# A sort beside 50 products: the bias as one bf16 product, and 20 tiles of h instead of 30 ahead of the first cross-lane level

## The chip, the cores and the metric

One Trainium2 chip, one core of it (core 0). The metric is the device time of one execution in microseconds, the median of the runs. A profiled execution gives the trace that is read here.

## The reference

`x` is 6250 x 256 (f32), `src` and `dst` are 100000 integers each below 6250. Cut to what matters:

```python
neighbors = x[dst]                                   # adjacency = stack([src, dst]); edge_trg = dst
repr = relu(neighbors @ fc_w + fc_b)                 # fc_w 256x256, fc_b 256
agg = segment_max(repr, src, num_segments=6250)      # edge_src = src
agg = maximum(agg, 0)
y = concat([x, agg], axis=1) @ weights_matrix        # 512x256
out = layernorm(x + y)                               # over the last axis, eps 1e-5
```

The bias `fc_b` is drawn with a spread of 0.1 and is not zero.

## The kernel before, in words

**What it computes, in stages.** Each row of `h = relu(x @ fc_w + fc_b)` is computed once per node and stored in DRAM (`h_rows`), as 50 tiles of 125 rows, in ten groups of `HG` = 5. Beside it VectorE sorts the 100000 edges by (src, dst): a bitonic merge sort over 128 lanes x 1024 keys. Then 782 rounds follow: in each, GpSimd gathers 128 rows of h by an indirect DMA (L364), and VectorE does one step of a segmented running maximum (L895); SP stores the running maxima in a table. Under the rounds TensorE counts edges per node with one-hot products (L512) and computes the base product `x @ (W1 + I)` tile by tile. At the end a tail gathers each node's maximum, multiplies it by the second half of the weights, adds the base and normalises.

**The sort.** Levels `k` = 1 to 10 stay inside a row: VectorE alone, `exchange` (a minimum, L699, and a maximum, L700). Levels 11 to 17 compare across lanes. For each, ScalarE multiplies the keys of a half by a sign (L596), TensorE transposes them to PSUM (L464), ScalarE copies the upper partners to SBUF (L600), VectorE does the cross-lane steps on the transposed keys, TensorE turns them back (L475), ScalarE copies a half (L603), and VectorE goes on in the row (L774, L775, then L699, L700). Half 1 goes first, so that one half's way through ScalarE and TensorE is beside VectorE's work on the other.

**The tiles of h.** One tile is `turn` (two transposes of x, L388), ScalarE's copy of it to SBUF (L417), `product` (two f32 products with fc_w, L406, and one more that adds the bias, L407: a row of ones as weights, the bias row as the moving operand, 1 row deep, f32) and ScalarE's relu (L432). Two slots of PSUM alternate. Each engine's program has its own fixed order. TensorE and ScalarE first do `LOOPED` groups (`LOOPED` = 6, so 30 tiles): two outright and the others in a loop; then come levels 11 to 17, and behind the transposes of each stand `PER_LEVEL` = 3 further tiles (`level_tiles`; two in level 17). `PER_LEVEL` is worked out from `LOOPED`: the tiles left over, divided by seven levels and rounded up. TensorE takes a level's transposes only after it has done all tiles that stand before them, and ScalarE a level's sign product only after all relus before it.

**Loads.** SP issues them in order: src, dst, all constants (`cst`: identity, a triangle, iota, signs, one column of row numbers, ones), the first group of x, fc_w, the two halves of wm, the bias, the second group of x. GpSimd waits for the constants and all four weight loads, adds the identity to the first half of wm (L352), sets `eps` (L353) and increments `s_wcat`, for which TensorE waits at its start (L453). VectorE waits for the constants ahead of its first signed keys (L695). ScalarE puts iota into PSUM at the start (L584).

**Next to the change.** SP stores each finished group of h and loads x two groups ahead (L282 to L290). GpSimd starts the rounds when all of h is stored (L356) and ScalarE has staged the first neighbour numbers (L360, L608), which VectorE decodes from the sorted keys (L800).

Of the kernel before, what the change touches and what calls it, by code (L numbers as in the profile page):

```python
# [18 lines left out]
ALU = mybir.AluOpType  # L19
ACT = mybir.ActivationFunctionType  # L20
F32 = mybir.dt.float32
# [3 lines left out]
P = 128  # L25
D = 256
# [28 lines left out]
HG = 5  # L55
GROUPS = NT // HG
AHEAD = NT - 2 * BODIES
LOOPED = 6
PER_LEVEL = -(-(NT - LOOPED * HG) // (LOGN - LOGW))
NORM_AFTER = [[], [], [0], [1, 2], [3, 4]]  # L60
EPS = 1e-5


C_ID, C_TRI, C_IOTA, C_SIGN, C_ROW, C_ONE = 0, P, 2 * P, 3 * P, 3 * P + 8, 4 * P
# [3 lines left out]
def build(nc, x, src, dst, fc_w, fc_b, wm, consts, out):  # L68
    assert NP * NT == NODES and AHEAD >= 2 and NP * EC == EDGES and 2 * HR * BODIES == ROUNDS and EC <= W
    ctx = ExitStack()  # L70
    with ctx:  # L71
        def sb(name, shape, dt):
            return ctx.enter_context(nc.sbuf_tensor(name, shape, dt))
# [4 lines left out]
        def sem(name):  # L78
            return ctx.enter_context(nc.semaphore(name))
# [9 lines left out]
        cst = sb("cst", [P, C_ALL], F32)  # L89
        w_cat = sb("w_cat", [P, DC, 2 * D], F32)  # L90
        w2 = sb("w2", [P, DC, D], F32)
        bias = sb("bias", [1, D], F32)
        x_again = sb("x_again", [P, 2, D], F32)
        xt = sb("xt", [P, 2, DC, P], F32)
        ring = sb("ring", [P, 2 * HR, D], F32)
# [67 lines left out]
        s_src = sem("src_loaded")  # L163
        s_dst = sem("dst_loaded")
        s_consts = sem("consts_loaded")
        s_weights = sem("weights_loaded")
        s_x = [sem(f"x_loaded_{s}") for s in range(2)]
        s_wcat = sem("w_cat_ready")
        s_xt_t = sem("x_transposed")
# [92 lines left out]
        @block.sync  # L262
        def _(sp):
            sp.dma_start(src_in[0:NP, :], src.rearrange("(p c) -> p c", c=EC)).then_inc(s_src, 16)
            sp.dma_start(dst_in[0:NP, :], dst.rearrange("(p c) -> p c", c=EC)).then_inc(s_dst, 16)
            sp.dma_start(cst[:, :], consts).then_inc(s_consts, 16)

            def load_x(g):
                for part in PARTS:
                    sp.dma_start(xg[g % 2][part, :, :], x_tiles[part, g * HG:(g + 1) * HG, :]).then_inc(s_x[g % 2], 16)  # L270

            load_x(0)
            sp.dma_start(w_cat[:, :, 0:D], fc_w.rearrange("(c p) n -> p c n", c=DC)).then_inc(s_weights, 16)
            sp.dma_start(w_cat[:, :, D:2 * D], wm[0:D, :].rearrange("(c p) n -> p c n", c=DC)).then_inc(s_weights, 16)
            sp.dma_start(w2[:, :, :], wm[D:2 * D, :].rearrange("(c p) n -> p c n", c=DC)).then_inc(s_weights, 16)
            sp.dma_start(bias[:, :], fc_b.rearrange("(a n) -> a n", a=1)).then_inc(s_weights, 16)
            load_x(1)

            sp.wait_ge(s_acc, 1)
            for h in range(2):  # L280
                sp.dma_start(table[ZERO_ROW:ZERO_ROW + 1, h * P:(h + 1) * P], state[0:1, h * P:(h + 1) * P]).then_inc(s_tab[h], 16)
            for g in range(GROUPS):  # L282

                sp.wait_ge(s_h, 2 + HG * (g + 1))
                for part in PARTS:
                    sp.dma_start(h_tiles[part, g * HG:(g + 1) * HG, :], hg[g % 2][part, :, :]).then_inc(s_h_st[g % 2], 16)
                if g + 2 < GROUPS:

                    sp.wait_ge(s_xt_t, HG * (g + 1))
                    load_x(g + 2)  # L290

            def load_x_again(n, slot):
                sp.dma_start(x_again[0:NP, slot, :], x_rows[:, bass.ds(n * D, D)]).then_inc(s_x_again[slot], 16)

            for n in range(2):
                load_x_again(n, n)

            for h in (1, 0):
                sp.wait_ge(s_run[h], run_end[LOGN])
                sp.dma_start(keys_dram.rearrange("(p c) -> p c", c=W)[:, half(h)], keys[held[LOGN]][:, half(h)]).then_inc(s_keys_st, 16)  # L300
            sp.wait_ge(s_keys_st, 32)
            chunks = keys_dram[BELOW - 1:BELOW - 1 + P * ROUNDS].rearrange("(p c) -> p c", c=ROUNDS)

            sp.dma_start(srt[:, 0:2 * HR + 1], chunks[:, 0:2 * HR + 1]).then_inc(s_srt_start, 16)
            sp.dma_start(srt[:, 2 * HR + 1:ROUNDS], chunks[:, 2 * HR + 1:]).then_inc(s_srt, 16)
            ends = keys_dram[BELOW - 1 + ROUNDS:BELOW - 1 + ROUNDS + P * ROUNDS].rearrange("(p c) -> p c", c=ROUNDS)
            sp.dma_start(srt[:, ROUNDS:ROUNDS + 1], ends[:, 0:1], allow_slow_non_contiguous=True).then_inc(s_srt, 16)
            for n in range(2, AHEAD):

                sp.wait_ge(s_b_turned, n - 1)  # L310
                load_x_again(n, n % 2)

            with sp.Fori(0, BODIES) as i:
                for h in range(2):

                    sp.wait_ge(s_b_turned, AHEAD + 2 * i + h - 1)
                    load_x_again(AHEAD + 2 * i + h, h)
                    for rounds in GROUPS_OF_ROUNDS:
                        a, e = rounds.start, rounds.stop
                        stored = s_tab[h] if e < HR else s_tab_end[h]  # L320
                        sp.wait_ge(s_acc, 1 + 2 * HR * i + HR * h + e)
                        sp.dma_start(table_rounds[:, bass.ds(2 * HR * i + HR * h + a, e - a), :],
                                     runmax[:, h * HR + a:h * HR + e, :]).then_inc(stored, 16)

            sp.wait_ge(s_fix, FIX_DONE)
            sp.dma_start(table[FIX0:FIX0 + P, :], fix_rows).then_inc(s_fix_st, 16)

            def store(g):
                for part in PARTS:
                    sp.dma_start(out_rows[part, bass.ds(g * HG * D, HG * D)],  # L330
                                 base[part, bass.ds(g * HG * D, HG * D)]).then_inc(s_out, 16)

            with sp.Fori(0, GROUPS - 1) as g:

                sp.wait_ge(s_norm, g * HG + HG)
                store(g)

            sp.wait_ge(s_last, HG - 2)
            sp.wait_ge(s_norm, NT - HG + 2)
            store(GROUPS - 1)  # L340
            sp.wait_ge(s_out, 32 * GROUPS)
            for s in range(2):
                sp.wait_ge(s_h_st[s], 32 * (GROUPS // 2))

        @block.gpsimd
        def _(pool):

            pool.wait_ge(s_consts, 16)
            pool.wait_ge(s_weights, 64)
            for c in range(DC):  # L350
                diag = w_cat[:, c, D + c * P:D + (c + 1) * P]
                pool.tensor_tensor(diag, diag, ident, ALU.add)  # L352
# [38 lines left out]
        def h_products(pe, tiles):  # L391
            def turn(g, s, j):
                slot = (s * HG + j) % 2
                if j == 0:
                    pe.wait_ge(s_x[s], 16 * (g - s) + 32)

                pe.wait_ge(s_xt_c, g * HG + j + 1)
                turn_x(pe, xg[s][:, j, :], slot).then_inc(s_xt_t, 1)

            def product(g, s, j):  # L400
                slot = (s * HG + j) % 2

                pe.wait_ge(s_xt_c, g * HG + j + 3)
                pe.wait_ge(s_h, g * HG + j + 1)
                for c in range(DC):
                    pe.matmul(mm_ps[0:NP, slot, 0:D], xt[:, slot, c, 0:NP], w_cat[:, c, 0:D], start=(c == 0), stop=False)  # L406
                pe.matmul(mm_ps[0:NP, slot, 0:D], ones[0:1, 0:NP], bias[0:1, :], start=False, stop=True).then_inc(s_mm, 1)  # L407

            turn(*tiles[0])
            for n, tile in enumerate(tiles):  # L410
                if n + 1 < len(tiles):
                    turn(*tiles[n + 1])
                product(*tile)
# [36 lines left out]

        @block.tensor
        def _(pe):
            pe.wait_ge(s_wcat, 1)  # L453
            for s in range(2):
                h_products(pe, group_tiles(s, s))
            with pe.Fori(1, LOOPED // 2) as b:
# [2 lines left out]
            for k in range(LOGW + 1, LOGN + 1):  # L459
# [8 lines left out]
                for b in (4, 5, 6, 7, 0, 1, 2, 3):  # L468
# [6 lines left out]
                    ins = pe.transpose(turned_back(b), keys[turned_held(k)][:, b * P:(b + 1) * P], ident)  # L475
                    if b in (7, 1, 3):
                        ins.then_inc(s_tr, 1)
                h_products(pe, level_tiles(k))


            def turn_base(n, slot):
# [13 lines left out]


            pe.wait_ge(s_h, 2 + NT)
            for n in range(AHEAD):
                turn_base(n, n % 2)
                product_base(n, n % 2)  # L500


            pe.wait_ge(s_fix, 1)
            pe.matmul(wrow_ps, ones, w_diag[:, :], start=True, stop=True).then_inc(s_zt, 1)

# [71 lines left out]
        def _(act):  # L577
# [2 lines left out]
            act.sem_inc(s_b_copied, 2)  # L580
            act.sem_inc(s_base, 2)
            act.sem_inc(s_at_c, 2)
            act.wait_ge(s_consts, 16)
            act.copy(iota_ps, cst[:, C_IOTA:C_IOTA + P]).then_inc(s_iota, 1)  # L584
            for s in range(2):
                h_evacuate(act, group_tiles(s, s))
            with act.Fori(1, LOOPED // 2) as b:
# [2 lines left out]
            for k in range(LOGW + 1, LOGN + 1):  # L590
# [10 lines left out]
                             pairs(tp[:, half(h)], 1 << (k - LOGW - 1))[1]).then_inc(s_up, 1)  # L601
                act.wait_ge(s_tr, level_base(k, 5) + 3)
                act.copy(upper_half, bp[:, half(1)]).then_inc(s_up, 1)  # L603
                h_evacuate(act, level_tiles(k))


            def stage_neighbours(h, t):
# [69 lines left out]
        def _(dve):  # L677
# [13 lines left out]
            dve.wait_ge(s_dst, 16)  # L691
            dve.tensor_tensor(key_bits[0:NP, 0:EC], key_bits[0:NP, 0:EC], dst_in[0:NP, :], ALU.bitwise_or).then_inc(s_sort, 1)
            dve.wait_ge(s_sort, 3)
            dve.wait_ge(s_consts, 16)
            dve.tensor_scalar(keys[0][:, 0:EC], keys[1][:, 0:EC], cst[:, C_SIGN:C_SIGN + 1], None, ALU.mult).then_inc(s_sort, 1)  # L695


# [138 lines left out]
            def node_rows():  # L836
                link = linked(s_cnt)

                dve.wait_ge(s_hot_free, 2 + 2 * BODIES)
                link(dve.tensor_copy(cnt, cnt_ps))  # L840
                link(dve.tensor_tensor_scan(incl, ones[:, 0:NT], cnt, 0.0, ALU.mult, ALU.add))
# [19 lines left out]
                link(dve.tensor_tensor(node_at[:, :], last, t_b, ALU.add))  # L861


            dve.wait_ge(s_iota, 1)
            dve.wait_ge(s_same, 2)
            def one_hots(i, h):
# [144 lines left out]
```

## Time and profile before

| | us |
|---|---|
| median of 3 runs | 1366.04 |
| lowest, highest | 1363.19, 1366.04 |
| the profiled execution | 1362.6 |
| its span, first to last instruction | 1360.0 |

Busy shares of the span, from the page: TensorE 438.0 us (32%), its weight loads 270.3, VectorE 799.2 (59%), ScalarE 156.2 (11%), GpSimd 804.9 (59%). The page cuts the span into 40 slices of 34 us:

```profile
PE   4999774432111121211212121121212112121296
DVE  6921999965555555555545555555554555556466
ACT  1222222110000000000000000000000000000056
POOL 0000000067777777777777777777777777777574
PEclk9999997665555555555555555555555555555599
```

PE is TensorE, DVE VectorE, ACT ScalarE, POOL GpSimd. Each digit is the busy share of a slice in tenths, 9 being 90% or more; PEclk is the TensorE clock that was granted, in tenths of full speed. The first eight slices are the sort and h, the last two or three the tail, and what lies between are the rounds. VectorE's third and fourth digits, 2 and 1, are the slices from 68 to 136 us. Busy shares are averages over a slice; which wait ends last has to be read from the timeline of the stage.

### The profile page before, as it was taken

How to read it: one execution, taken by the hardware profiler on the slowest of the kernel's cores; microseconds unless marked ns; L12 is line 12 of the kernel's file. 1: busy time of each engine (PE TensorE's matmuls, PEld its weight loads, DVE VectorE, ACT ScalarE, POOL GpSimd, SP SyncE). 2: the span in 40 equal slices, each digit the busy share in tenths (PEclk: the TensorE clock that was granted, in tenths of full speed). 3: DMA queues.
4: the chain of work that ended last, by engine and by line, in shares of the span. 5: the costliest groups of instructions: out<-in, count | busy, mean ns of one | idle time of the engine just before them, and what ended most of it. 6: DMA issues, size and time to landing. Idle time of an engine off the chain costs nothing. (4 is left out here: it accounts for less than half of the span.)

```text
span 1360.0 us, 10213 instructions
## 1 busy us (share of the span) xinstructions
PE 438.0 (32%) x1903; PEld 270.3 (20%) x1903; DVE 799.2 (59%) x1639; ACT 156.2 (11%) x451; POOL 804.9 (59%) x840
## 2 busy tenths in 40 slices
PE   4999774432111121211212121121212112121296
PEld 2555443221011010100101010110101001010175
DVE  6921999965555555555545555555554555556466
ACT  1222222110000000000000000000000000000056
POOL 0000000067777777777777777777777777777574
PEclk9999997665555555555555555555555555555599
DMA  3222110056666666666666666666666666666456
GB/s 94 76 76 75 38 38 19 26 166 209 221 197 222 219 202 229 198 223 206 207 224 209 217 198 222 212 205 224 205 219 202 220 210 202 227 207 216 152 161 197
DMA packets 79706, 240.50 MB, mean 177 GB/s; under 512 B 17821, under 2 KB 24970, under 8 KB 79690
## 3 DMA queue, kind: packets, MB, share of 16 engines
q0 software_dynamic: 39984, 109.24, 28.8%
q1 hardware_dynamic: 39706, 131.09, 26.2%
q8 instruction: 5, 0.08, 0.0%
q14 instruction: 11, 0.09, 0.0%
HBM read 124.30 MB, written 115.95 MB: 177 GB/s over the span
## 5 line engine op out<-in xcount | busy, mean ns | idle before, releaser
L364 POOL DMA_INDIRECT ring<-h_rows,nbr_now x782 | 755.2, 966 | 498.3 <-ACT nbr_now L608 260.4
L895 DVE SCALAR_TENSOR_TENSOR runmax<-runmax,same_now,ring 128x256 f32<-128x256 f32 x782 | 381.3, 488 | 441.0 <-DMA ring<-h_rows,nbr_now 419.4
L512 PE MATMUL tp<-hot_i,hot_p 128*128 128x50 bf16 x782 | 40.9, 218 | 717.2 <-DVE hot_i L872 717.2
L512 PEld LDWEIGHTS tp<-hot_i,hot_p 128*128 128x128 bf16 x782 | 34.8, 119 | 749.3 <-DVE hot_i L872 749.3
L870 DVE TENSOR_TENSOR hot_p<-bp,node_p 128x2176 bf16<-128x2176 f32 x46 | 111.4, 2421 | 4.9 <-issue 4.3
L492 PE MATMUL mm_ps<-w_cat,xt 128*125 128x256 f32 x200 | 102.8, 667 | 23.0 <-ACT xt L417 23.0
L699 DVE TENSOR_TENSOR ring<-ring 128x256 f32<-128x256 f32 (+5 forms) x238 | 106.7, 448 | 3.5
L700 DVE TENSOR_TENSOR ring<-ring 128x256 f32<-128x256 f32 (+5 forms) x238 | 106.1, 446 | 0.0
L417 ACT COPY xt<-xt_ps 128x250 f32<-128x250 f32 x150 | 55.2, 369 | 360.8 <-PE xt_ps L388 313.5
L406 PE MATMUL mm_ps<-w_cat,xt 128*125 128x256 f32 x200 | 94.7, 624 | 0.7 <-ACT xt L417 0.2
L608 ACT COPY nbr_now<-nbr 128x17 int32 (+1 forms) x46 | 9.4, 206 | 541.3 <-DVE runmax L895 540.7
L492 PEld LDWEIGHTS mm_ps<-w_cat,xt 128*125 128x125 f32 x200 | 57.6, 319 | 52.0 <-ACT xt L417 42.5
L406 PEld LDWEIGHTS mm_ps<-w_cat,xt 128*125 128x125 f32 x200 | 56.4, 311 | 22.1 <-issue 7.5
L382 POOL DMA_INDIRECT ring<-running_max,node_at x50 | 47.3, 946 | 19.8 <-issue 10.7
L407 PE MATMUL mm_ps<-bias,cst 1*125 1x256 f32 x100 | 56.5, 662 | 0.0
L388 PE MATMUL xt_ps<-cst,x_again 125*128 125x125 f32 x100 | 33.6, 439 | 63.1 <-DMA x_again<-in_x 57.7
L872 DVE TENSOR_TENSOR hot_i<-bp,node_i 128x850 bf16<-128x850 f32 x46 | 47.5, 1034 | 0.0
L699 DVE TENSOR_TENSOR ring<-tp,ring 128x256 f32<-128x256 f32 (+1 forms) x15 | 6.1, 406 | 52.5 <-ACT ring L600 52.5
L388 PE MATMUL xt_ps<-cst,runmax 125*128 125x125 f32 x100 | 29.7, 425 | 19.0 <-POOL eps L353 19.0
L432 ACT ACTIVATE runmax<-mm_ps 125x256 f32<-125x256 f32 x50 | 19.2, 384 | 124.1 <-PE mm_ps L407 124.1
L617 ACT COPY base<-mm_ps 125x256 f32 (+1 forms) x50 | 18.6, 372 | 111.4 <-PE mm_ps L492 111.4
L388 PEld LDWEIGHTS xt_ps<-cst,x_again 125*128 125x128 f32 x100 | 15.0, 207 | 70.9 <-issue 62.9
(109 smaller groups left out, 372.3 us busy)
## 6 DMA issues: line engine op xcount, KB each, us to landing
running_max<-runmax SPq DMA_DIRECT2D x92, 640.0 KB
running_max<-runmax SPq DMA_DIRECT2D x46, 512.0 KB
running_max<-runmax SPq DMA_DIRECT2D x46, 384.0 KB, 3.2
ring<-h_rows,nbr_now POOLq DMA_INDIRECT x782, 3.1
x_again<-in_x SPq DMA_DIRECT2D x50, 125.0 KB
runmax<-in_x SPq DMA_DIRECT2D x10, 560.0 KB
h_rows<-runmax SPq DMA_DIRECT2D x10, 560.0 KB
out_y<-base SPq DMA_DIRECT2D x10, 560.0 KB
```

The costliest lines, as they stand in the source:

```text
L364: pool.indirect_dma_start(ring[:, h * HR + r, :], None, h_dram, bass.IndirectOffsetOnAxis(ap=nbr_now[:, h, r:r + 1], axis=0)).then_inc(s_r ...
L388: ins = pe.transpose(xt_ps[:, slot, c * P:c * P + NP], rows[0:NP, c * P:(c + 1) * P], ident[0:NP, 0:NP])
L406: pe.matmul(mm_ps[0:NP, slot, 0:D], xt[:, slot, c, 0:NP], w_cat[:, c, 0:D], start=(c == 0), stop=False)
L407: pe.matmul(mm_ps[0:NP, slot, 0:D], ones[0:1, 0:NP], bias[0:1, :], start=False, stop=True).then_inc(s_mm, 1)
L417: act.copy(xt[:, slot, :, 0:NP], xt_ps[:, slot, 0:D].rearrange("p (c n) -> p c n", c=DC)[:, :, 0:NP]).then_inc(copied, 1)
L492: ins = pe.matmul(mm_ps[0:NP, slot, 0:D], xt[:, slot, c, 0:NP], w_cat[:, c, D:2 * D], start=(c == 0), stop=(c == DC - 1))
L512: ins = pe.matmul(cnt_ps, hot_p[:, h, r, :], hot_i[:, h, r, :], start=False, stop=False, skip_group_check=True)
L699: dve.tensor_tensor(out_low, low, high, ALU.min)
L700: return dve.tensor_tensor(out_high, low, high, ALU.max)
L870: dve.tensor_tensor(hot_p[:, h, :, :], iota_ps.unsqueeze(1).to_broadcast([P, HR, P]), node_p[:, bass.ds(t0, HR)].unsqueeze(2).to_broadcast ...
L872: dve.tensor_tensor(hot_i[:, h, :, :], iota_ps[:, 0:NT].unsqueeze(1).to_broadcast([P, HR, NT]), node_i[:, bass.ds(t0, HR)].unsqueeze(2).to ...
L895: dve.scalar_tensor_tensor(out=runmax[:, slot, :], in0=runmax[:, slot - 1 if slot else 2 * HR - 1, :], scalar=same_now[:, h, r:r + 1], in1 ...
```

## The change

- `LOOPED` goes from 6 to 4, so 20 tiles stand ahead of level 11. `PER_LEVEL` becomes 5, and levels 11 to 16 hold one group each; level 17 holds none.
- The bias enters h by one bf16 product. Three bf16 parts of the f32 bias (each the rounding of what the ones before left over) lie in rows 0, 32 and 64 of a 96-row tile that is zero elsewhere; the weights are 96 rows of ones in bf16. GpSimd makes the parts: three memsets, five instructions on 96 x 256, each behind the one before, and three one-row copies.
- SP loads only the sign and row columns of the constants and the identity at first, then the bias row three times (behind GpSimd's memset of its tile), fc_w, two groups of x, the rest of the weights and the rest of the constants.
- TensorE's start waits for the identity, fc_w and the bias parts. The wait for `s_wcat` goes ahead of the base tiles. VectorE's L695 waits for the sign columns alone.
- The iota copy into PSUM goes from ScalarE's start to VectorE, ahead of the rounds.

```diff
-LOOPED = 6
+LOOPED = 4
+BIAS_ROWS = (0, 32, 64)
+BIAS_K = 96
...
-            sp.dma_start(cst[:, :], consts).then_inc(s_consts, 16)
+            sp.dma_start(cst[:, C_SIGN:C_ROW + 1], consts[:, C_SIGN:C_ROW + 1]).then_inc(s_sign, 16)
+            sp.dma_start(cst[:, C_ID:C_ID + P], consts[:, C_ID:C_ID + P]).then_inc(s_ident, 16)
...
+            sp.wait_ge(s_bias_zero, 1)
+            for row in BIAS_ROWS:
+                sp.dma_start(bias[row:row + 1, :], fc_b.rearrange("(a n) -> a n", a=1)).then_inc(s_bias_ld, 16)
+            sp.dma_start(w_cat[:, :, 0:D], fc_w.rearrange("(c p) n -> p c n", c=DC)).then_inc(s_fcw, 16)
             load_x(0)
-            sp.dma_start(w_cat[:, :, 0:D], fc_w.rearrange("(c p) n -> p c n", c=DC)).then_inc(s_weights, 16)
+            load_x(1)
             sp.dma_start(w_cat[:, :, D:2 * D], wm[0:D, :].rearrange("(c p) n -> p c n", c=DC)).then_inc(s_weights, 16)
             sp.dma_start(w2[:, :, :], wm[D:2 * D, :].rearrange("(c p) n -> p c n", c=DC)).then_inc(s_weights, 16)
-            sp.dma_start(bias[:, :], fc_b.rearrange("(a n) -> a n", a=1)).then_inc(s_weights, 16)
-            load_x(1)
+            sp.dma_start(cst[:, C_TRI:C_SIGN], consts[:, C_TRI:C_SIGN]).then_inc(s_consts, 16)
+            sp.dma_start(cst[:, C_ONE:C_ONE + P], consts[:, C_ONE:C_ONE + P]).then_inc(s_consts, 16)
...
-            pool.wait_ge(s_consts, 16)
-            pool.wait_ge(s_weights, 64)
+            pool.memset(bias[:, :], 0.0).then_inc(s_bias_zero, 1)
+            pool.memset(bias_parts[:, :], 0.0).then_inc(s_bias_step, 1)
+            pool.memset(ones_b[:, :], 1.0).then_inc(s_bias_step, 1)
+            pool.wait_ge(s_bias_ld, 16 * len(BIAS_ROWS))
+            pool.tensor_copy(bias_head[:, :], bias[:, :]).then_inc(s_bias_step, 1)
+            pool.wait_ge(s_bias_step, 3)
+            pool.tensor_tensor(bias_rest[:, :], bias[:, :], bias_head[:, :], ALU.subtract).then_inc(s_bias_step, 1)
+            pool.wait_ge(s_bias_step, 4)
+            pool.tensor_copy(bias_next[:, :], bias_rest[:, :]).then_inc(s_bias_step, 1)
+            pool.wait_ge(s_bias_step, 5)
+            pool.tensor_tensor(bias_rest[:, :], bias_rest[:, :], bias_next[:, :], ALU.subtract).then_inc(s_bias_step, 1)
+            pool.wait_ge(s_bias_step, 6)
+            pool.tensor_copy(bias_last[:, :], bias_rest[:, :]).then_inc(s_bias_step, 1)
+            pool.wait_ge(s_bias_step, 7)
+            for n, part in enumerate((bias_head, bias_next, bias_last)):
+                row = BIAS_ROWS[n]
+                pool.tensor_copy(bias_parts[row:row + 1, :], part[row:row + 1, :]).then_inc(s_bias, 1)
+                pool.wait_ge(s_bias, n + 1)
+
+            pool.wait_ge(s_ident, 16)
+            pool.wait_ge(s_weights, 32)
...
-                pe.matmul(mm_ps[0:NP, slot, 0:D], ones[0:1, 0:NP], bias[0:1, :], start=False, stop=True).then_inc(s_mm, 1)
+                pe.matmul(mm_ps[0:NP, slot, 0:D], ones_b[:, :], bias_parts[:, :], start=False, stop=True).then_inc(s_mm, 1)
...
-            pe.wait_ge(s_wcat, 1)
+            pe.wait_ge(s_ident, 16)
+            pe.wait_ge(s_fcw, 16)
+            pe.wait_ge(s_bias, len(BIAS_ROWS))
...
             pe.wait_ge(s_h, 2 + NT)
+            pe.wait_ge(s_wcat, 1)
...
+            pe.wait_ge(s_consts, 32)
             pe.wait_ge(s_fix, 1)
...
-            act.wait_ge(s_consts, 16)
-            act.copy(iota_ps, cst[:, C_IOTA:C_IOTA + P]).then_inc(s_iota, 1)
...
-            dve.wait_ge(s_consts, 16)
+            dve.wait_ge(s_sign, 16)
...
+            dve.wait_ge(s_consts, 32)
+            dve.tensor_copy(iota_ps, cst[:, C_IOTA:C_IOTA + P]).then_inc(s_iota, 1)
```

## Rows read from the trace of the kernel before

**Rows 1.** Waits, 0 to 290 us: waiter <- releaser: us in total, times, longest us.

```profile
POOL ring L364 <- ACT nbr_now L608: 260.4, 1, 260.4
DVE ring L699 <- ACT ring L600: 52.5, 3, 50.6
```

**Rows 2.** Costliest groups of the page: busy us, mean ns, idle before.

```profile
L364 POOL DMA_INDIRECT ring<-h_rows,nbr_now x782 | 755.2, 966 | 498.3 <-ACT nbr_now L608 260.4
```

**Rows 3.** Timeline of DVE: start us, us, instruction, [idle before <-releaser].

```profile
76.71 0.42 DVE L700 TENSOR_TENSOR ring<-ring 128x256 f32<-128x256 f32 x1
...
128.49 0.43 DVE L699 TENSOR_TENSOR ring<-tp,ring 128x256 f32<-128x256 f32 x1 [50.56 <-ACT ring L600]
...
145.77 0.42 DVE L699 TENSOR_TENSOR ring<-tp,ring 128x256 f32<-128x256 f32 x1
...
148.03 0.42 DVE L699 TENSOR_TENSOR ring<-tp,ring 128x256 f32<-128x256 f32 x1 [0.71 <-ACT ring L600]
```

**Rows 4.** Timeline of ACT, end of the looped tiles and of level 11's.

```profile
126.31 0.90 ACT L596 ACTIVATE ring<-ring,cst 128x256 f32<-128x256 f32 x2
...
142.86 0.38 ACT L432 ACTIVATE runmax<-mm_ps 125x256 f32<-125x256 f32 x1 [2.76 <-PE mm_ps L407]
143.58 0.91 ACT L596 ACTIVATE ring<-ring,cst 128x256 f32<-128x256 f32 x2 [0.34 <-DVE ring L700]
```

**Rows 5.** Timeline of PE, end of the looped tiles and level 11's.

```profile
124.78 1.21 PE L407 MATMUL mm_ps<-bias,cst 1*125 1x256 f32 x2
...
131.93 1.04 PE L388 MATMUL xt_ps<-cst,runmax 125*128 125x125 f32 x4
...
141.61 1.21 PE L407 MATMUL mm_ps<-bias,cst 1*125 1x256 f32 x2
```

**Rows 6.** Timeline of all engines, 13 to 27 us.

```profile
13.79 0.64 DVE L695 TENSOR_SCALAR ring<-ring,cst 128x800 f32<-128x800 f32 x1 [0.30 <-DMA cst<-in_consts]
...
17.71 1.19 POOL L352 TENSOR_TENSOR w_cat<-w_cat,cst 128x128 f32<-128x128 f32 x2 [17.26 <-DMA bias<-in_fc_b]
17.75 0.84 DVE L699 TENSOR_TENSOR ring<-ring 128x400 f32<-128x400 f32 x1
...
18.99 1.09 PE L388 MATMUL xt_ps<-cst,runmax 125*128 125x125 f32 x4 [18.99 <-POOL eps L353]
19.37 0.58 DVE L699 TENSOR_TENSOR ring<-ring 128x400 f32<-128x400 f32 x1
...
20.13 2.07 PE L406 MATMUL mm_ps<-w_cat,xt 128*125 128x256 f32 x4
...
22.13 1.21 PE L407 MATMUL mm_ps<-bias,cst 1*125 1x256 f32 x2
...
25.59 1.21 PE L407 MATMUL mm_ps<-bias,cst 1*125 1x256 f32 x2
...
26.73 0.68 PE L388 MATMUL xt_ps<-cst,runmax 125*128 125x125 f32 x2
```

**Rows 7.** Timeline of PE in levels 15 and 16.

```profile
210.45 1.89 PE L475 MATMUL bp<-cst,ring 128*128 128x128 f32 x6 [4.38 <-DVE ring L700]
...
215.51 0.69 PE L407 MATMUL mm_ps<-bias,cst 1*125 1x256 f32 x2
216.13 0.43 PE L388 MATMUL xt_ps<-cst,runmax 125*128 125x125 f32 x2
216.40 1.03 PE L406 MATMUL mm_ps<-w_cat,xt 128*125 128x256 f32 x4
217.36 0.69 PE L407 MATMUL mm_ps<-bias,cst 1*125 1x256 f32 x2
...
237.07 2.07 PE L406 MATMUL mm_ps<-w_cat,xt 128*125 128x256 f32 x4
```

**Rows 8.** Windows of PE: stretch, length, busy (instructions), granted clock, DMA share, GB/s.

```profile
236.00:238.00 2.00, 1.96 (x7) 0.50 0.00 0
```

**Rows 9.** Timeline of PE, the first bf16 products.

```profile
294.35 0.89 PE L512 MATMUL tp<-hot_i,hot_p 128*128 128x50 bf16 x17 [4.38 <-DVE hot_i L872]
```

More of the change, by code:

```diff
@@ L91, in build @@
         w2 = sb("w2", [P, DC, D], F32)
-        bias = sb("bias", [1, D], F32)
+        bias = sb("bias", [BIAS_K, D], F32)
+        bias_head = sb("bias_head", [BIAS_K, D], BF16)
+        bias_rest = sb("bias_rest", [BIAS_K, D], F32)
+        bias_next = sb("bias_next", [BIAS_K, D], BF16)
+        bias_last = sb("bias_last", [BIAS_K, D], BF16)
+        bias_parts = sb("bias_parts", [BIAS_K, D], BF16)
+        ones_b = sb("ones_b", [BIAS_K, NP], BF16)
         x_again = sb("x_again", [P, 2, D], F32)
@@ L165, in build @@
         s_consts = sem("consts_loaded")
+        s_sign = sem("signs_loaded")
+        s_ident = sem("identity_loaded")
+        s_fcw = sem("fc_weights_loaded")
         s_weights = sem("weights_loaded")
+        s_bias_zero = sem("bias_rows_cleared")
+        s_bias_ld = sem("bias_rows_loaded")
+        s_bias_step = sem("bias_steps")
+        s_bias = sem("bias_parts_ready")
         s_x = [sem(f"x_loaded_{s}") for s in range(2)]
@@ L477, in _ @@
                         ins.then_inc(s_tr, 1)
-                h_products(pe, level_tiles(k))
+                if level_tiles(k):
+                    h_products(pe, level_tiles(k))
             def turn_base(n, slot):
@@ L603, in _ @@
                 act.copy(upper_half, bp[:, half(1)]).then_inc(s_up, 1)
-                h_evacuate(act, level_tiles(k))
+                if level_tiles(k):
+                    h_evacuate(act, level_tiles(k))
             def stage_neighbours(h, t):
@@ L861, in node_rows @@
                 link(dve.tensor_tensor(node_at[:, :], last, t_b, ALU.add))
+            dve.wait_ge(s_consts, 32)
+            dve.tensor_copy(iota_ps, cst[:, C_IOTA:C_IOTA + P]).then_inc(s_iota, 1)
             dve.wait_ge(s_iota, 1)
```

## The prediction, written before the changed kernel ran

> **What bounds the kernel now.** The page's slices show three stages: some 270 us with VectorE and TensorE busy and GpSimd at rest (the sort, and h), about a thousand of GpSimd's gathers, and a tail on TensorE. The waits of the first 290 us come next [rows 1]. GpSimd's long one is not its own fault: its first gather waits 260.4 us, to 279.3, for ScalarE's staged neighbours, which come from the finished sort. Then 782 gathers run one after another, 966 ns each, with 0.30 between [rows 2], so the kernel ends a fixed time after the sort, and every microsecond taken out ahead of the first gather is one of the whole. The other row is the find: VectorE, which does the sort, stands still once for 50.6 us, for ScalarE's `upper` copy.
>
> The timelines show why. VectorE ends the last in-row step of level 10 for half 1 at 76.71 + 0.42 = 77.13 us; its first cross-lane step comes at 128.49 [rows 3]. That step needs ScalarE's sign product, TensorE's transposes and ScalarE's copy, and ScalarE starts the sign product only at 126.31, behind its last relu of the 30 looped tiles [rows 4], which waits for TensorE's last L407 (124.78 + 1.14 = 125.92) [rows 5]. So ahead of level 11 TensorE is the bound, from 18.99 on, where GpSimd's `eps` released it [rows 6]. Six groups of five tiles take 125.92 - 18.99 = 106.93 us, 17.82 each. A tile takes 25.59 - 22.13 = 3.46, and of that the two passes of the one-row f32 bias product 26.73 - 25.59 = 1.14 [rows 6].
>
> In the levels it is different. TensorE starts its three tiles at 131.93 and is through at 141.61 + 1.14 = 142.75 [rows 5]; ScalarE's last relu ends at 143.24, and the next sign product starts at 143.58, released by VectorE [rows 4]. The three tiles take 10.82 us and just fit, with 0.34 to spare. VectorE takes up the transposed half at 145.77 without a gap before it [rows 3], so a later sign product would delay the sort by as much.
>
> **The clock of TensorE.** The four L406 passes at 20.13 take 2.07 us [rows 6], as those at 237.07 [rows 7] in a stretch granted 0.50 [rows 8], and those at 216.40 take 1.03 [rows 7]. So the work up to some 215 us ran at the lower level, 1.2 GHz, though the page grants it 0.9 and more: that is the record ahead of its first change. For 100 us TensorE worked without a gap and never rose; 1.14 of each 3.46 us was the one-row product. It rose right after a stretch from 210.45 to 215.51 that held transposes and L406, and no L407 [rows 7]. I read this so: work with the one-row product in it does not raise the clock here, the same work without it does.
>
> **The change, part by part.** *The wait removed.* With 20 tiles ahead TensorE needs four groups of 17.82 - 5 x (1.14 - b) = 12.12 + 5b us, where b is the new product's time. No row shows a 96-row bf16 product over 256 columns. Nearest: 17 bf16 products of 50 columns take 0.89 us [rows 9], 52 ns each, which by columns is 0.27 for 256. Lower end: an L388 pass of 125 f32 columns at the upper level, (216.40 - 216.13) / 2 = 0.14 [rows 7]. Upper end: 1.14, no gain at all. I take 0.3, next to the bf16 row. Four groups then take 54.5 us at 1.2 GHz. By the Trainium skill's page TensorE: Matmul & The Clock Gate (sections Back-to-back issue gap and LDWEIGHTS) 256 columns and a load of 125 come to 0.32 us, an estimate from that page's figures; four groups would take 54.9.
>
> *TensorE's start.* It waits no longer for `s_wcat` but for identity, fc_w and the bias parts. GpSimd's eight bias instructions stand one behind the other: at L352's 0.6 us (128 elements) to 1.2 (twice as many) they take 5 to 10 us [rows 6], behind a bias that was last of its queue, had landed when L352 started at 17.71, and now goes ahead of x. I put the start at 19, between 13 and 23. Tile 20 is evacuated at 19 + 54.5 + 0.5 = 74.0, ahead of VectorE's 77.13: VectorE becomes the bound. The sign product starts at 77.16, and with 128.49 - 126.31 = 2.18 us from it to the step [rows 3, 4] the step starts at 79.34. **Gain 128.49 - 79.34 = 49.15 us.** The cover is 3.1 us thick at 1.2 GHz; what TensorE is later than that, VectorE waits.
>
> *Levels 11 to 16 get five tiles, level 17 none.* At 1.2 GHz five tiles take 10.82 + 2 x 3.46 - 5 x (1.14 - b) = 12.04 + 5b = 13.54 us, and 0.49 to the end of the relu: 14.03, where the sign product was due 143.58 - 131.93 = 11.65 after their start [rows 4, 5]. That is 2.38 us late in each of six levels, **14.3** in all. At the upper level a tile takes 217.36 - 215.51 = 1.85 us [rows 7], a factor 0.535. If the clock rises some 4 us into the burst, as it did from 210.45 (2.1 us of transposes, then 3.0 of tiles), the remaining 9.5 us of it take 5.1, and the relu ends at 141.5, 2 us early. A rise anywhere in the first 8 us of the burst hides it. Nothing in the burst is like what held the clock. I take 0 for the levels, with 14.3 as the other end. Where the clock is still high at the next transposes, the 0.71 us wait at 148.03 [rows 3] shrinks, and others like it: 0 to 3 gained, I take 1.0.
>
> *The split loads.* VectorE's L695 waited 0.30 us for all constants [rows 6] and now for nine columns of them; the landing of dst ahead of it may move by 1 either way. I take 0.3 gained. *GpSimd beside the sort.* While L352 ran twice in 1.19 us, VectorE's L699 took 0.84 us where the next took 0.58 [rows 6]: 0.26 lost for one GpSimd instruction. Eight more cost 2.1 if all fall into the sort and 0 if they are over when it starts at 14.4; I take 1.0. The Trainium skill's SBUF — State Buffer (section Who interferes with whom) says that a VectorE `tensor_tensor` with both inputs in SBUF and a GpSimd instruction that reads SBUF shut each other out for a whole instruction. By that all of the 5 to 10 us could be lost, and the sum would be 4 to 9 higher; the row shows less than half of GpSimd's time lost.
>
> *At no cost.* SP's new wait is for one GpSimd memset at the start, and what stands behind it (bias, fc_w, x, wm) is needed later than TensorE's start or by it, and is in that term. The iota copy goes from ScalarE to VectorE behind the decode; the first one-hots were counted at 294.35 [rows 9], 15 us after the first gather, and VectorE's step is half of a gather's time (488 ns, `runmax` on the page), so it catches up; without this cover it would cost its own 0.3. The `w_cat` sums only have to be there for the base tiles. Base tiles 0 and 1 move into level 17, behind its transposes, where the two h tiles were.
>
> **Sum**, against the profiled execution's 1362.6 us (span 1360.0 and 2.6 around it): -49.15 + 0 - 1.0 - 0.3 + 1.0 = -49.5, so 1313.1. The profiled run lies 3.4 below the median of 1366.04 and 0.6 below the lowest; I put the changed kernel's median 2 above the sum, **1315 us**.
>
> **Rivals.** *The clock stays low in the levels* (0.19). Against it: the rise from 210.45. For it: there is one such rise ahead of the gathers in these rows, and transposes fill part of each tile. Then the levels cost 14.3 and the 1.0 is not gained: 1328.4, median 1330. The Trainium skill's TensorE: Matmul & The Clock Gate (section Part 4: PE-mode transpose) says that transposes do not bring the upper level, which would favour this rival; the stretch before the rise was transposes for more than half.
>
> *The bias chain is the new wait* (0.06). If its steps take 2 us each and TensorE starts at 30, tile 20 is evacuated at 85.0 at the lower level, 7.9 after 77.13, on top of the first rival: 1336, median 1338. With a risen clock the 54.5 are 29.2, and it is hidden again.
>
> *The new product is no cheaper, and the clock stays low* (0.02): slower. At b = 1.14 four groups take 71.3 us, the sign product starts at 90.8 and the gain shrinks to 35.5; each level is 17.74 + 0.49 - 11.65 = 6.58 late, 39.5 in six. Net +4.0, and 0.7 for the start: 1367.3, median 1369. The balance turns at a b of about 1.05. For it: no row shows this form. Against: the bf16 row.
>
> *The change does not do what it says* (0.01): another wait of the same length holds VectorE at level 11. The trace shows none near it.
>
> **How the numbers follow.** The forecast has 0.72; its own range is 1309 to 1322 (dst's landing, GpSimd beside the sort, 0 to 3 in the levels, one or two levels without a rise). The first rival stretches it to 1332; some 0.15 stays outside. 0.2%, 2.7 us, is what a measurement of this kernel can tell from no change: faster by more 0.97, within it 0.01, slower 0.02.
>
> **What would show it.** L699's long idle shrinks from 50.56 to about 1.4 us. TensorE's pitch falls to 2.6 us a tile at the lower level or near 1.4 at the upper, and a change of the grant is recorded inside the first 77 us. ScalarE's sign product is released by VectorE in levels 12 to 17; where it comes right behind a relu, the first rival is right. The first gather moves from 279.3 to 230, and the time from it to the end stays. I am wrong if gathers get slower, or if TensorE waits for bias parts past 23 us.

## The result, and the profile after

The changed kernel takes 1314.28 us in the median of 4 runs (1313.66 to 1315.22), against 1366.04 (1363.19 to 1366.80). The ratio is 0.9625, with a 95% interval of 0.9609 to 0.9642. The profiled execution took 1313.66 us, its span is 1311.8; before they were 1362.6 and 1360.0.

The waits of the first 240 us, which answer to [rows 1] (waiter <- releaser: us in total, times, longest):

```profile
POOL ring L404 <- ACT nbr_now L652: 208.8, 1, 208.8
...
DVE ring L743 <- ACT ring L643: 2.2, 2, 1.5
```

VectorE's 50.6 us are gone, and GpSimd's wait is shorter by 51.6. VectorE's timeline, which answers to [rows 3] (start us, us, instruction, [idle before <- releaser]):

```profile
77.97 0.42 DVE L743 TENSOR_TENSOR ring<-tp,ring 128x256 f32<-128x256 f32 x1
...
80.23 0.29 DVE L743 TENSOR_TENSOR ring<-tp,ring 128x128 f32<-128x128 f32 x1 [1.50 <-ACT ring L643]
...
97.78 0.43 DVE L743 TENSOR_TENSOR ring<-tp,ring 128x256 f32<-128x256 f32 x1 [0.71 <-ACT ring L643]
```

The first cross-lane step comes at 77.97 with no idle before it, where it came at 128.49. ScalarE's timeline, which answers to [rows 4]:

```profile
75.78 0.91 ACT L639 ACTIVATE ring<-ring,cst 128x256 f32<-128x256 f32 x2 [27.32 <-DVE ring L744]
...
109.11 0.39 ACT L472 ACTIVATE runmax<-mm_ps 125x256 f32<-125x256 f32 x1 [0.59 <-PE mm_ps L447]
111.67 0.91 ACT L639 ACTIVATE ring<-ring,cst 128x256 f32<-128x256 f32 x2 [2.17 <-DVE ring L744]
```

ScalarE now waits 27.3 us for VectorE ahead of level 11. Ahead of level 13 it waits 2.17 us for it, after five relus where there were three: the tiles of the levels are hidden. The timeline of TensorE shows why; it answers to [rows 5 to 7]:

```profile
21.32 0.42 PE L447 MATMUL mm_ps<-bias_parts,ones_b 96*125 96x256 bf16 x1
21.53 0.62 PE L428 MATMUL xt_ps<-cst,runmax 125*128 125x125 f32 x2
...
23.66 0.28 PE L447 MATMUL mm_ps<-bias_parts,ones_b 96*125 96x256 bf16 x1
...
24.85 0.27 PE L447 MATMUL mm_ps<-bias_parts,ones_b 96*125 96x256 bf16 x1
...
47.77 0.27 PE L447 MATMUL mm_ps<-bias_parts,ones_b 96*125 96x256 bf16 x1
76.34 1.12 PE L506 MATMUL tp<-cst,ring 128*128 128x128 f32 x4 [28.30 <-ACT ring L639]
...
82.77 2.07 PE L446 MATMUL mm_ps<-w_cat,xt 128*125 128x256 f32 x4
...
85.19 1.03 PE L446 MATMUL mm_ps<-w_cat,xt 128*125 128x256 f32 x4
```

TensorE started at 18.34. The first two tiles are 23.66 - 21.32 = 2.34 us apart, the next two 24.85 - 23.66 = 1.19: the clock rose from 1.2 to 2.4 GHz some 5 us after the start, and tile 20 is done at 48. In level 11 the four L446 passes take 2.07 us, the next four 1.03: the clock fell while TensorE stood idle for 28 us, and rose again within the burst. The windows give the grant once it is recorded (stretch, length, busy of PE, PEld, DVE, ACT, POOL, grant, DMA share, GB/s):

```profile
60.00:70.00 10.00, 0.00 (x0) 0.00 (x0) 9.76 (x23) 0.00 (x0) 0.00 (x0) 0.50 0.00 0
...
80.00:100.00 20.00, 13.52 (x58) 9.82 (x57) 17.95 (x55) 7.33 (x19) 0.00 (x0) 0.67 0.22 65
```

Where the 48.94 us between the two profiled executions went:

| stretch | before | after | difference |
|---|---|---|---|
| start to first cross-lane step | 128.49 | 77.97 | -50.52 |
| from there to the first gather | 279.31 - 128.49 = 150.82 | 228.96 - 77.97 = 150.99 | +0.17 |
| first gather to the end of the span | 1080.69 | 1082.84 | +2.15 |
| around the span | 2.6 | 1.86 | -0.74 |

The third line is scatter: in the profiles of the eleven runs below, whose edits change nothing after the first gather, that stretch is between 1080.1 and 1085.1 us.

### The profile page after: what moved, and what is told of

It reads as the page before. It is cut to its first block and busy times, and to the rows that moved or that the text cites. A ratio compares the mean times of both kernels' runs of the same rounds, so it can differ in the third digit from the quotient of the medians.

```text
span 1311.8 us, 10084 instructions
## 1 busy us (share of the span) xinstructions
PE 344.6 (26%) x1853; PEld 234.9 (18%) x1853; DVE 800.9 (61%) x1640; ACT 153.3 (12%) x450; POOL 809.9 (62%) x851
## 5 line engine op out<-in xcount | busy, mean ns | idle before, releaser
L535 PE MATMUL mm_ps<-w_cat,xt 128*125 128x256 f32 x200 | 103.5, 672 | 23.0 <-ACT xt L457 23.0
L535 PEld LDWEIGHTS mm_ps<-w_cat,xt 128*125 128x125 f32 x200 | 57.8, 320 | 52.0 <-ACT xt L457 42.5
L446 PE MATMUL mm_ps<-w_cat,xt 128*125 128x256 f32 x200 | 60.2, 431 | 1.1 <-ACT xt L457 0.8
L446 PEld LDWEIGHTS mm_ps<-w_cat,xt 128*125 128x125 f32 x200 | 38.4, 214 | 9.5 <-ACT xt L457 4.5
L506 PE MATMUL tp<-cst,ring 128*128 128x128 f32 x56 | 15.6, 432 | 60.9 <-ACT ring L639 60.9
L428 PE MATMUL xt_ps<-cst,runmax 125*128 125x125 f32 x100 | 21.6, 324 | 19.3 <-POOL bias_parts L385 18.3
L694 ACT ACTIVATE base<-base,shift,rstd (+1 forms) x47 | 25.8, 593 | 0.0
L591 PE MATMUL xt_ps<-cst,ring 128*128 128x128 f32 x100 | 20.6, 289 | 15.8 <-issue 8.6
```

The lines of the kernel that those rows point to most:

```text
L428: ins = pe.transpose(xt_ps[:, slot, c * P:c * P + NP], rows[0:NP, c * P:(c + 1) * P], ident[0:NP, 0:NP])
L535: ins = pe.matmul(mm_ps[0:NP, slot, 0:D], xt[:, slot, c, 0:NP], w_cat[:, c, D:2 * D], start=(c == 0), stop=(c == DC - 1))
```

## Experiments

Two questions stood at the start. Does the gain come from moving ten tiles behind the levels, or from the clock? And if from the clock, what held it down: the one-row depth of the old bias product, its length, or f32?

**1. The tiles alone.**

```diff
 (kernel before)
-LOOPED = 6
+LOOPED = 4
```

> The kernel before with LOOPED = 4 alone: 20 tiles ahead and five in each of levels 11 to 16, the one-row f32 bias product and the old loads kept. Theory (the one-row product keeps TensorE at 1.2 GHz): four groups of 17.8 us from 18.99 end at 90.3, the first cross-lane step comes at 93 instead of 128.5 (35.5 us gained), and each level is 6.6 us late, 26 us if levels 15 and 16 rise as they did before, 39.5 if none does: 1357 to 1370, nearly all of it given back. Rival (the gain comes from moving ten tiles out of the way, whatever the product): about 1314.

Measured: 1346.37 us (1341.23 to 1347.76), ratio 0.9848 (0.9820 to 0.9877). Neither range held it. VectorE's timeline of this kernel:

```profile
92.97 0.42 DVE L701 TENSOR_TENSOR ring<-tp,ring 128x256 f32<-128x256 f32 x1 [14.83 <-ACT ring L601]
...
154.20 0.42 DVE L701 TENSOR_TENSOR ring<-tp,ring 128x256 f32<-128x256 f32 x1 [6.43 <-ACT ring L601]
...
181.60 0.42 DVE L701 TENSOR_TENSOR ring<-tp,ring 128x256 f32<-128x256 f32 x1 [6.31 <-ACT ring L601]
...
233.56 0.42 DVE L701 TENSOR_TENSOR ring<-tp,ring 128x256 f32<-128x256 f32 x1 [6.43 <-ACT ring L601]
```

and the first L407 of level 12, where the clock rose, and of level 13, where it did not:

```profile
117.83 0.77 PE L407 MATMUL mm_ps<-bias,cst 1*125 1x256 f32 x2
...
136.97 1.21 PE L407 MATMUL mm_ps<-bias,cst 1*125 1x256 f32 x2
```

The first cross-lane step comes 35.52 us earlier, as reckoned. After it three levels of six are late by 6.3 to 6.4 us each, where 6.58 had been reckoned. In the other three (levels 11, 12 and 15) the clock rose, before the first L407 of the level was through; I had let it rise in two levels at most. 35.5 less three times 6.4 is 16.3, and the first gather is 16 us earlier. So moving tiles gains a good third of the whole, and rather more than half of its own 35 us is given back in levels where the clock stays low.

**2. The bias product alone, 30 tiles ahead.**

```diff
 (changed kernel)
-LOOPED = 4
+LOOPED = 6
```

> The changed kernel with LOOPED = 6, so 30 tiles ahead as before, with the bf16 product and the split loads. Theory: the clock rises in the looped tiles, a group takes about 7 us, tile 30 is done near 62 us, ahead of VectorE, and the time is that of the changed kernel, 1313 to 1316. Rival (the ten tiles moved are the gain): TensorE is late again at level 11; at 1.2 GHz six groups of 13.5 us end at 100: 1338.

Measured: 1314.59 us (1312.16 to 1316.39), ratio 0.9630 (0.9608 to 0.9651). Tile 30 starts its last product at 63.29, and ScalarE then waits 13.0 us for VectorE. With the new product the move of ten tiles is worth nothing.

**3. The old product, made deep with zeros.**

```diff
 (kernel before)
-        bias = sb("bias", [1, D], F32)
+        bias = sb("bias", [96, D], F32)
...
+            sp.wait_ge(s_bias_zero, 1)
-            sp.dma_start(bias[:, :], fc_b...)
+            sp.dma_start(bias[0:1, :], fc_b...)
...
+            pool.memset(bias[:, :], 0.0).then_inc(s_bias_zero, 1)
...
-                pe.matmul(..., ones[0:1, 0:NP], bias[0:1, :], ...)
+                pe.matmul(..., ones[0:96, 0:NP], bias[:, :], ...)
```

> The kernel before with the f32 bias product made 96 rows deep (95 of them zeros in the bias tile), 30 tiles ahead, nothing else changed: two f32 passes as long as before. If the depth of one row held the clock down: it rises some microseconds after 19 us, tiles take 1.85 us, tile 30 is done near 78 us and the first cross-lane step comes at about 80 instead of 128.5: 1315 to 1319. If it was the length of the f32 product or f32 itself: still 1.2 GHz and 3.46 us a tile, 1366, no change.

Measured: 1314.38 us (1312.23 to 1315.63), ratio 0.9619 (0.9599 to 0.9638). Loads, tiles ahead, type and number of passes are those of the kernel before; 95 rows of the moving operand are zeros, and the weights are 96 rows of ones instead of one. TensorE's timeline:

```profile
22.27 1.06 PE L410 MATMUL mm_ps<-bias,cst 96*125 96x256 f32 x2
23.12 0.62 PE L391 MATMUL xt_ps<-cst,runmax 125*128 125x125 f32 x2
...
24.95 0.60 PE L410 MATMUL mm_ps<-bias,cst 96*125 96x256 f32 x2
...
26.46 0.60 PE L410 MATMUL mm_ps<-bias,cst 96*125 96x256 f32 x2
```

A tile takes 26.46 - 24.95 = 1.51 us where it took 3.46. The clock rose within the second tile. So it was not f32: making the product deep is enough, with rows of zeros. Weights and moving operand became deeper together, and which of the two counts is not shown. The deep product is also the shorter one at 1.2 GHz, 23.12 - 22.27 = 0.85 us against 1.14 [rows 6].

**4. One-row products in bf16: one, and three.** The first run cuts the changed kernel's product to one row (the two smaller parts of the bias are left out); the second adds all three parts, each by a one-row product.

```diff
 (changed kernel, first run)
-                pe.matmul(..., ones_b[:, :], bias_parts[:, :], ...)
+                pe.matmul(..., ones_b[0:1, :], bias_parts[0:1, :], ...)
 (changed kernel, second run)
-                pe.matmul(..., ones_b[:, :], bias_parts[:, :], ...)
+                for part in (bias_head, bias_next, bias_last):
+                    ins = pe.matmul(..., ones_b[0:1, :], part[0:1, :], ...)
```

> The changed kernel with the bias product cut to its first row (1 row deep, bf16, 256 columns): the bias is added only as rounded to bf16, the two other parts are left out of the product. If a one-row product as such holds the clock down: no rise in the looped tiles, five tiles at 1.2 GHz are 2.4 us late in each of six levels, about 1328. If it held the clock by the share of the time that it took (1.14 of 3.46 us, now some 0.3 of 2.6): the clock rises as in the changed kernel, 1313 to 1316.

> The changed kernel with the same three bf16 parts added by three one-row products instead of one of 96 rows: some 1.2 us of each tile at 1.2 GHz is one-row work again, in bf16. Theory (one-row work holds the clock down when it takes a good part of the time, whatever the type): no rise in the looped tiles, 20 tiles end near 90 us, some levels are 6 to 7 us late as in the run with the tiles alone: 1335 to 1355. Rival (f32 in one row is what held it, bf16 does not): the clock rises, 1314 to 1316.

Measured: with one 1314.44 us (1313.48 to 1315.52), ratio 0.9627 (0.9609 to 0.9645). With three 1333.6 us (1330.57 to 1341.92), ratio 0.9794 (0.9764 to 0.9824), just under the stretch expected. TensorE with one:

```profile
22.64 0.47 PE L447 MATMUL mm_ps<-bias_parts,ones_b 1*125 1x256 bf16 x1
23.04 0.68 PE L428 MATMUL xt_ps<-cst,runmax 125*128 125x125 f32 x2
...
25.14 0.32 PE L447 MATMUL mm_ps<-bias_parts,ones_b 1*125 1x256 bf16 x1
...
26.62 0.32 PE L447 MATMUL mm_ps<-bias_parts,ones_b 1*125 1x256 bf16 x1
```

and with three:

```profile
25.03 0.47 PE L448 MATMUL mm_ps<-bias_head,ones_b 1*125 1x256 bf16 x1
25.30 0.41 PE L448 MATMUL mm_ps<-bias_next,ones_b 1*125 1x256 bf16 x1
25.51 0.41 PE L448 MATMUL mm_ps<-bias_last,ones_b 1*125 1x256 bf16 x1
25.86 0.68 PE L428 MATMUL xt_ps<-cst,runmax 125*128 125x125 f32 x2
...
28.17 0.47 PE L448 MATMUL mm_ps<-bias_head,ones_b 1*125 1x256 bf16 x1
```

With one, the tiles close up to 26.62 - 25.14 = 1.48 us; with three they keep 28.17 - 25.03 = 3.14 to the end of the looped tiles at 84 us. So bf16 is held down as f32 was, and a one-row product as such does not hold the clock: three of them in each tile do, one does not. VectorE with three waits 8.24 us at level 11 and 4.85 us in each of two later levels. The formula of the forecast, with 25.86 - 25.03 = 0.83 us for b, gives 12.04 + 5 x 0.83 + 0.49 - 11.65 = 5.03.

One-row products differ in another thing: their weights are loaded late. With one of them, the weight load starts only together with the product, at 22.64, after 0.65 us without a load; in experiment 3 the load for L410 starts at 21.85, 0.42 us ahead of its product. This wait is not what holds the clock: both runs of this experiment have it as they come to L447 or L448 (0.65 us at 22.64, 0.66 at 25.03), and the clock stays low only with three.

**5. Eight more GpSimd instructions beside the sort,** each behind the one before.

```diff
 (changed kernel)
+            for n in range(8):
+                pool.tensor_tensor(spare[:, :], bias[:, :], bias_rest[:, :], ALU.add)   # or: tensor_copy(spare, bias)
```

> The changed kernel with eight more GpSimd additions of 96x256 f32 (two inputs in SBUF, result not used) between the bias parts and the w_cat sums, so beside VectorE's sort. If GpSimd and VectorE shut each other out for whole instructions: 8 x 0.88 us = 7.0 later, 1321. If each costs what a subtraction cost in the changed kernel's trace (an exchange step 0.92 instead of 0.57): 8 x 0.35 = 2.8, 1317.

> The changed kernel with eight more GpSimd copies of 96x256 f32 (one input) in the same place. If copies shut VectorE out for their whole length: 8 x 0.6 us = 5 later, 1319. If each costs what a conversion cost in the changed kernel's trace (0.76 instead of 0.57): 8 x 0.19 = 1.5, 1316. If one-input work costs nothing: 1314.

Measured: with additions 1317.91 us (1315.37 to 1320.16), with copies 1314.40 (1312.69 to 1316.33). The timeline with the additions:

```profile
19.18 8.05 POOL L391 TENSOR_TENSOR spare<-bias,bias_rest 96x256 f32<-96x256 f32 x8
...
21.60 0.98 DVE L748 TENSOR_TENSOR ring<-ring 128x400 f32<-128x400 f32 x1
...
23.63 0.98 DVE L748 TENSOR_TENSOR ring<-ring 128x400 f32<-128x400 f32 x1
```

and with the copies:

```profile
18.86 5.41 POOL L391 COPY spare<-bias 96x256 f32<-96x256 f32 x8
...
19.95 0.65 DVE L748 TENSOR_TENSOR ring<-ring 128x400 f32<-128x400 f32 x1
...
21.32 0.65 DVE L748 TENSOR_TENSOR ring<-ring 128x400 f32<-128x400 f32 x1
```

Beside additions a pair of VectorE's exchange instructions takes 23.63 - 21.60 = 2.03 us, beside copies 21.32 - 19.95 = 1.37, alone 1.09. Four pairs fit into each stretch: an addition costs VectorE 0.47 us, a copy 0.14. Full exclusion had been reckoned at 7.0 for the additions. The time of the first run is 3.6 above the changed kernel's (ratio 0.9652, 0.9636 to 0.9669; the intervals of the two still overlap by 0.0006), that of the second within its scatter.

**6. Without the bf16 parts.** The changed kernel with experiment 3's product: f32, 96 rows of which 95 are zeros, one bias load, GpSimd's eight bias instructions gone. It was run twice, the second time beside the changed kernel on one chip.

```diff
 (changed kernel)
-            for row in BIAS_ROWS:
+            for row in (0,):
...
-                pe.matmul(..., ones_b[:, :], bias_parts[:, :], ...)
+                pe.matmul(..., ones_f[:, :], bias[:, :], ...)
```

> The changed kernel (20 tiles ahead, split loads) with the bias as one f32 product 96 rows deep, 95 of them zeros, in place of the three bf16 parts: GpSimd's eight bias instructions are gone, one bias load instead of three. Theory: VectorE's first exchange keeps its 1.2 us early start and loses only what the two L392 sums cost, so the first cross-lane step comes at about 76.7 instead of 77.97 and the median is 1.3 below the changed kernel's, 1313. Rival (GpSimd's instructions beside the sort cost nothing, the start is set by dst): within 0.3 of the changed kernel, 1314.3.

> The changed kernel once more, beside the run with the deep f32 product and on the same chip: 1314.3 as before, and VectorE's wait for dst ends somewhere between 11.3 and 12.4 us, as it did in the other profiles.

> The changed kernel with one 96-row f32 bias product (95 rows of zeros) and no bf16 parts, once more beside the changed kernel on one chip. Theory (GpSimd's eight instructions cost the sort 0.8 to 1.3 us): 1 to 2 us below the run of the changed kernel. Rival: no difference, within 0.5.

Measured: 1312.40 us (1310.94 to 1313.05), ratio 0.9616 (0.9603 to 0.9629); again 1310.78 (1310.66 to 1311.59), ratio 0.9607 (0.9594 to 0.9621), beside the changed kernel's 1314.51 (1312.33 to 1315.43), ratio 0.9630 (0.9615 to 0.9645). The runs of the two do not overlap there, the intervals of the ratios do by 0.0006. In the profiles of the second pair the step of half 0 at level 11 comes at 79.24 and 80.46: 1.2 us, though dst was there only at 12.04 with the deep product and at 11.62 in the changed kernel. So some 1.6 us of the difference (1.2, and 0.42 for the later dst) are GpSimd's eight instructions; the cause of the rest of the 3.7 stays open. This version has the lowest time of those so far, and adds the f32 bias in one product with fewer instructions.

**7. Keep the clock up between the levels.**

```diff
 (kernel of experiment 6)
                 if level_tiles(k):
                     h_products(pe, level_tiles(k))
+                    for n in range(6):
+                        pe.matmul(xt_ps[:, 0, D:2 * D], ident, w_cat[:, 0, 0:D], start=True, stop=True)
```

> The kernel of the run before, with six f32 products of 128 x 256 (result not used) behind the five tiles of each of levels 11 to 16, so that TensorE works up to 2.6 us longer at the upper level. If the clock is still high at the next transposes, four of them take about 0.56 us instead of 1.11 and VectorE's waits of 0.7 and 0.45 us per level shrink: 1 to 3 us faster, 1310 to 1311.5. Rival: the clock falls in the gaps between the transposes anyway: no change. Other side: where the filler is still running when the sign product is done, it delays the transposes, up to 1 us a level.

Measured: 1310.19 us (1309.02 to 1311.59), ratio 0.9602 (0.9588 to 0.9617); the kernel without the filler has 1310.78 (1310.66 to 1311.59) on the same chip. The 1 to 3 us that were expected did not come: the medians differ by 0.6, and the runs of the two overlap. The timeline with it:

```profile
89.96 2.75 PE L502 MATMUL xt_ps<-w_cat,cst 128*128 128x256 f32 x12
92.55 0.60 PE L485 MATMUL tp<-cst,ring 128*128 128x128 f32 x4
```

and VectorE's next wait of this kind, [0.36] in place of [0.76]:

```profile
95.56 0.43 DVE L724 TENSOR_TENSOR ring<-tp,ring 128x256 f32<-128x256 f32 x1 [0.36 <-ACT ring L624]
```

The transposes do run at the upper level, 0.60 us for four instead of 1.11. From level 11's half 0 to the turning back of level 17 it takes 207.99 - 78.30 = 129.69 us, without the filler 209.19 - 79.24 = 129.95. All that a high clock gives there is 0.3 us: VectorE's own steps are the bound in the levels. Most of the other difference between the profiles is dst, which was there at 11.01 and not 12.04.

## The prediction, point by point

**The bound and the wait: right.** The forecast was 1315, measured 1314.28. The first gather was put at 230 and came at 228.96.

**VectorE's wait at level 11: mis-sized, by a misreading.** The row at 76.71 [rows 3] was taken for the end of half 1. It is half 0's: ScalarE's sign product, released by VectorE, started at 75.78, so half 1 was done 1.4 us earlier than I had it; VectorE's own work went on behind that row, to 128.49 - 50.56 = 77.93 [rows 3]. The step comes at 77.97 and not 79.34, without a wait; the wait falls to half 0, 1.50 us. The term is 50.52, not 49.15, with the start's 0.1 in it.

**The price b and TensorE's pace: too high, without effect.** b is 21.53 - 21.32 = 0.21 us at 1.2 GHz, where 0.3 was taken, and a tile 2.34 where 2.6 was; the bias product also follows the f32 products sooner than it did, 21.32 - 19.45 = 1.87 us after they start and not 22.13 - 20.13 = 2.00 [rows 6]. The start, put at 19, was 18.34. Tile 20 was done at 48 because the clock rose.

**The clock and the levels: right.** The rise was the step on which 14.3 us hung, and it came in the looped tiles and in every one of the six levels, 1.8 to 5.5 us after the level's first tile began, where up to 8 would have done (the rise that the forecast read this from came 215.51 - 212.56 = 2.95 us after its first tile [rows 7], not 4). ScalarE waits 2.2 us or more for VectorE each time, where 2 had been worked out. What had been read from a single rise, that work with the one-row product in it does not raise the clock, was too coarse in one thing: experiment 4 shows a rise with a short one-row product in each tile. With the old product, or three short ones, it held: in levels 11 to 16 the kernel before rose twice, experiment 1 three times and the run with three products four times, each time no later than 0.2 us into the level's first bias product.

What the Trainium skill says of transposes (TensorE: Matmul & The Clock Gate, section Part 4: PE-mode transpose), that the upper level does not come with them, does not hold here. The second profile of the changed kernel decides it, at level 11:

```profile
76.58 1.11 PE L506 MATMUL tp<-cst,ring 128*128 128x128 f32 x4 [27.94 <-ACT ring L639]
...
81.91 1.00 PE L428 MATMUL xt_ps<-cst,runmax 125*128 125x125 f32 x4
83.00 1.13 PE L446 MATMUL mm_ps<-w_cat,xt 128*125 128x256 f32 x4
83.96 0.27 PE L447 MATMUL mm_ps<-bias_parts,ones_b 96*125 96x256 bf16 x1
```

TensorE stood idle for 28 us and then did nothing but transposes from 76.58 on, four of them in 1.11 us; its first four L446 passes are already at the upper level, 83.96 - 83.00 = 0.96 us. As a forecast for this kernel that rule of the Trainium skill would have been 14 us too high.

**1.0 gained in the transposes: did not come.** Behind a burst TensorE stands idle for 3 to 5 us until the next sign product, and the L506 take 1.1 us again; the wait at 97.78 is 0.71 as before. Experiment 7 shows the term was too large even with the clock kept up: 0.3.

**The split loads and GpSimd beside the sort: each too small, together right.** VectorE's first exchange starts at 13.26 and not 14.46, 1.2 earlier instead of 0.3: 0.3 is the wait for all constants, the rest is dst, which was there at 11.55 against 12.49. How much of that the split loads brought is not clear: in the nine other profiles with split loads dst was there between 11.01 and 12.74, in the three without them at 12.49, 12.64 and 13.03. Then GpSimd's instructions take it back: the eleventh exchange instruction starts at 20.57, before at 20.46, so 1.31 are lost where 1.0 was taken. The sum is +0.1, forecast +0.7. The profile of these steps:

```profile
12.88 0.87 POOL L375 TENSOR_TENSOR bias_rest<-bias,bias_head 96x256 f32<-96x256 f32 x1
13.26 0.92 DVE L743 TENSOR_TENSOR ring<-ring 128x400 f32<-128x400 f32 x1
13.81 0.62 POOL L377 CAST bias_next<-bias_rest 96x256 bf16<-96x256 f32 x1
...
20.57 0.58 DVE L743 TENSOR_TENSOR ring<-ring 128x400 f32<-128x400 f32 x1
```

The full exclusion that the Trainium skill states (SBUF — State Buffer, section Who interferes with whom) does not fit the sizes: eight additions that take 8.05 us cost VectorE 3.8. In experiment 5 an instruction with two inputs on GpSimd costs VectorE three times what one with a single input does.

**The rivals.** None came true whole. *The new product is no cheaper, and the clock stays low* is nearly experiment 1: its 6.58 us per low level was measured as 6.3 to 6.4, and only half of the levels were low, so the balance never came near zero.

The mechanism of the sum held; the hits of its small terms are partly errors that cancel (-1.4 at level 11, +1.0 for the transposes, -0.6 for the start).

## What to carry to other kernels

Where TensorE works without a gap and its instructions still take twice their time, look for shallow products in the stream: filling the moving operand up with rows of zeros cost nothing and took 51 us of 1366 here, as much as the whole change. Judge the clock from durations in the timeline, not from the grant before its first recorded change: the kernel before is given 1.00 from 20 to 120 us, while its four L406 passes take 2.07 us. Before moving work out of the way of a wait, ask whether the place it goes to has room at the clock it will run at: of 35 us won, 19 were lost again there.

## What the runs showed of the hardware that was not expected

- A one-row product is longer than a 96-row one of the same columns at 1.2 GHz: 1.14 against 0.85 us in f32, 23.04 - 22.64 = 0.40 against 0.21 in bf16.
- Depth raised the clock even where the extra rows of the moving operand were all zeros.
- Transposes alone raised the clock, after 28 us without work (the second profile of the changed kernel, 76.58 to 83.00).
- The same stream (transposes, then tiles with the old product) rose in three levels and stayed low in three others of one execution, and rose only ahead of or in the first old product of a level; which level it is was not settled.
- A GpSimd addition of 96x256 f32 costs the VectorE exchanges beside it 0.47 us, a copy 0.14.
